# Two statistics transpositions moved from the ring of score tiles to the tail place, and the last GELU tile written twice by ScalarE

### What does this kernel compute?

```python
mod = silu(c) @ ada_w.T + ada_b            # shifts, scales and gates
h = modulate(layernorm(x))
attn = (q @ k.T) * scale; attn = softmax(where(mask, attn, -1e9))
x = x + gate_msa * ((attn @ v) @ proj_w.T + proj_b)
h = gelu(modulate(layernorm(x)) @ fc1_w.T + fc1_b, tanh form) @ fc2_w.T + fc2_b
x = x + gate_mlp * h
```

### Which lines change?

In a stage with an MLP (`m is not None`), turn 0 (the maxima of the first 24 score tiles) and turn 2 (the reciprocals of the row sums) no longer are units of the ring: TensorE transposes them into the second half of the tail. Turn 1 stays in the ring. Each of the two waits for VectorE's addition of the MLP tile that held that half, and the next use of the half waits for VectorE's copy of the transposed rows. The last of the eight GELU tiles gets its high part from a second activation on ScalarE, as the other seven do, in place of a copy on VectorE; its low part is taken one score tile earlier. The names Q_PAIR, K_PAIR and V_PAIR point to other places of the ring, so that each stage's first score tile takes the place of the queries.

```diff
-Q_PAIR, K_PAIR, V_PAIR = 2, 0, 1
+Q_PAIR, K_PAIR, V_PAIR = 0, 1, 2
 ...
-def query_units():
+def query_units(with_mlp):
 ...
-        if t == TURN0_AFTER:
+        if t == TURN0_AFTER and not with_mlp:
             units.append(("turn", 0))
-def key_units():
+def key_units(with_mlp):
 ...
-        if j == TURN2_AT:
+        if j == TURN2_AT and not with_mlp:
             units.append(("turn", 2))
 ...
 # ScalarE, gelus
-                    if alone or i < JT * HALVES - 1:
-                        nc.scalar.activation(u_hi[j][:, half * N:(half + 1) * N], src, ACT.Gelu_apprx_tanh, bias=bias)
+                    nc.scalar.activation(u_hi[j][:, half * N:(half + 1) * N], src, ACT.Gelu_apprx_tanh, bias=bias)
                     nc.scalar.activation(src, src, ACT.Gelu_apprx_tanh, bias=bias).then_inc(u_hi_ready, 1)
 ...
 # VectorE
-            def u_last_high(m):
+            def u_last_low(m):
                 i = JT * HALVES - 1
                 dve.wait_ge(u_hi_ready, JT * HALVES * (m + 1))
-                nc.vector.tensor_copy(u_hi[JT - 1][:, N:2 * N], fc1_place(i)).then_inc(u_last_hi, 1)
-            def u_last_low(m):
-                i = JT * HALVES - 1
-                dve.wait_ge(u_last_hi, m + 1)
                 nc.vector.tensor_tensor(u_lo[JT - 1][:, N:2 * N], ...)
 ...
-                    nc.vector.tensor_copy(rows[which, :], place(units, "turn", i)[which, 0:P]).then_inc(stat_t_ready, 1)
+                    src = tail_place(1) if m is not None and i != 1 else place(units, "turn", i)
+                    nc.vector.tensor_copy(rows[which, :], src[which, 0:P]).then_inc(stat_t_ready, 1)
 ...
                     if m is not None and t == 1:
-                        u_last_high(m)
-                    if m is not None and t == 2:
                         u_last_low(m)
 ...
 # TensorE: weigh, fill, and the loop over the units
                         pe.wait_ge(exp_done, 2 * TILES * n + TILES + keys_through(kt))
+                    elif kt == 0 and m is not None:
+                        pe.wait_ge(stat_t_ready, 3 * n + 3)
 ...
                         if what == "fc2":
+                            if i == TT - 1 and part == 0:
+                                pe.wait_ge(stat_t_ready, 3 * n + 1)
 ...
+                def turn(i, dst):
+                    pe.wait_ge(stat_ready, 3 * n + i + 1)
+                    nc.tensor.transpose(dst[:, 0:P], turns[i][0][:, :], ident[:, :]).then_inc(stat_turned, 1)
 ...
                         fill(i)
+                        if m is not None and i == TURN0_AFTER:
+                            pe.wait_ge(fc2_added, TT * m + TT - 2)
+                            turn(0, tail_place(1))
 ...
                         fill(TILES + i)
+                        if m is not None and i == TURN2_AT - 1:
+                            pe.wait_ge(fc2_added, TT * (m + 1))
+                            turn(2, tail_place(1))
 ...
-                    pe.wait_ge(exp_done, 2 * TILES * n + TILES + Q_EARLY_AFTER)
+                    pe.wait_ge(exp_done, 2 * TILES * n + TILES + Q_EARLY_AFTER + (m is None))
```

More of the change, by code:

```diff
@@ L352, in block_kernel @@
         u_ready = sem("u_ready")
-        u_last_hi = sem("u_last_hi")
         fc2_full = sem("fc2_full")
@@ L964, in step @@
                 due = fillers(n, m is not None)[1]
-                units = query_units() + key_units()
+                units = query_units(m is not None) + key_units(m is not None)
                 def moved_out(t):
@@ L1694, in step @@
                         fill(i)
+                        if m is not None and i == TURN0_AFTER:
+                            pe.wait_ge(fc2_added, TT * m + TT - 2)
+                            turn(0, tail_place(1))
                     elif what == "turn":
-                        pe.wait_ge(stat_ready, 3 * n + i + 1)
-                        nc.tensor.transpose(dst[:, 0:P], turns[i][0][:, :], ident[:, :]).then_inc(stat_turned, 1)
+                        turn(i, dst)
                     elif what == "key":
```

### What does the profiler show before the change?

How to read it: one execution, slowest core, us unless ns; L and a number is a source line. 1 busy time by engine, 2 the same in 40 slices (tenths; PEclk the granted TensorE clock), 3 DMA queues, 4 the chain that set the end, 5 groups by cost and what they waited for, 6 DMA issues and landing times.

```text
span 2146.7 us, 25771 instructions
## 1 busy us (share of the span) xinstructions
PE 2029.5 (95%) x9184; PEld 1320.2 (61%) x9184; DVE 1174.3 (55%) x1684; ACT 1502.0 (70%) x2210; POOL 480.7 (22%) x377
## 2 busy tenths in 40 slices
PE   7898988999999999999999999999999999998999
PEld 6544535475665747566574766747566574655887
DVE  5856739276382728558363474926528272555224
ACT  4788877688485777868668486878848577587322
POOL 2131110140212113153210302254121210232120
PEclk9999998899999999999999999999999999999999
DMA  5623200351303105072220303128030310404111
GB/s 177 176 70 80 58 30 1 87 169 60 103 18 71 36 21 150 22 178 88 86 78 22 103 21 86 65 72 215 21 99 9 75 45 21 132 22 103 60 39 59
DMA packets 65131, 162.53 MB, mean 76 GB/s; under 512 B 9429, under 2 KB 12005, under 8 KB 62215
## 3 DMA queue, kind: packets, MB, share of 16 engines
q1 hardware_dynamic: 65034, 161.26, 26.8%
HBM read 94.99 MB, written 14.70 MB: 51 GB/s over the span
## 4 chain that ended last, share of the span: by engine, by line
PE 71%; DVE 13%; ACT 8%; issue 4%; DMA 1%; SPq 1%; POOL 0%; DVEq 0%; ACTq 0%; POOLq 0%
PE pair L1705 13%; PE tail L1613 12%; PE tail L1466 9%; DVE neg_max L1309 8%; PE pair L1423 7%; PE tail L1423 7%; PE pair L1446 6%; PE pair L1691 6%; PE pair L1466 4%; ACT pair L979 4%; PE pair L1491 3%; ACT probs L996 2%; SPq L460 1%; DVE attn_acc L1193 1%; PE pair L1407 1%
## 5 line engine op out<-in xcount | busy, mean ns | idle before, releaser
L979 ACT ACTIVATE pair<-pair,neg_max 128x1024 f32<-128x1024 f32 x512 | 557.5, 1089 | 109.0 <-DVE neg_max L1309 107.3
L1309 DVE TENSOR_REDUCE neg_max<-pair 128x1 f32<-128x1024 f32 x512 | 604.3, 1215 | 44.3 <-PE pair L1691 42.6
L996 ACT ACTIVATE probs<-pair 128x1024 f32<-128x1024 f32 x512 | 494.4, 1021 | 86.0 <-PE pair L1705 53.0
L1691 PE MATMUL pair<-k_st,q_st 97*128 97x512 f32 x896 | 295.4, 414 | 32.8 <-ACT pair L979 30.3
L1705 PE MATMUL pair<-q_st,k_st 99*128 99x512 f32 x896 | 278.4, 423 | 18.4 <-ACT probs L996 12.4
L1705 PEld LDWEIGHTS pair<-q_st,k_st 99*128 99x128 f32 x896 | 149.5, 188 | 206.2 <-ACT probs L996 139.2
L1613 PE MATMUL tail<-probs,v_tok 128*32 128x512 f32 x2048 | 271.4, 608 | 2.3 <-ACT probs L996 2.3
L672 POOL TENSOR_TENSOR w_lo<-w_in,w_hi 128x512 fp32r<-128x512 f32 x128 | 162.3, 1287 | 477.0 <-ACT w_hi L887 291.2
L1691 PEld LDWEIGHTS pair<-k_st,q_st 97*128 97x128 f32 x896 | 160.5, 191 | 111.6 <-ACT pair L979 73.7
L687 POOL TENSOR_TENSOR qkv_lo<-qkv_in,qkv_hi 128x512 fp32r<-128x512 f32 x48 | 61.5, 1297 | 728.8 <-DVE qkv_hi L1147 588.7
L1351 DVE TENSOR_TENSOR attn_ch<-tail,den_bc 128x512 f32<-128x512 f32 x32 | 22.1, 691 | 334.6 <-PE tail L1613 334.0
(11 more groups left out here) (156 smaller groups left out, 3256.4 us busy)
## 6 DMA issues: line engine op xcount, KB each, us to landing
w_in<-in_wfc SPq DMA_DIRECT2D x16, 1026.0 KB, 4.9
w_in<-in_wfc SPq DMA_DIRECT2D x64, 256.0 KB, 3.0
q_st<-q_hi SPq DMA_DIRECT2D x112, 128.0 KB, 2.4
k_st<-k_hi SPq DMA_DIRECT2D x112, 128.0 KB, 2.4
qkv_in<-in_wqkv SPq DMA_DIRECT2D x16, 769.5 KB, 4.5
attn_acc<-in_x SPq DMA_DIRECT2D x4, 2048.0 KB, 9.1
mlp_acc<-in_fc_b SPq DMA_DIRECT2D x4, 2048.0 KB, 16.0
q_st<-q_lo SPq DMA_DIRECT2D x56, 128.0 KB, 2.4
```

The costliest lines, as they stand in the source:

```text
L979: nc.scalar.activation(dst[:, :], dst[:, :], ACT.Exp, bias=neg_max[:, t:t + 1], accum_out=den[:, t:t + 1]).then_inc(exp_done, 1)
L996: nc.scalar.activation(probs[:, (kt % 2) * HG + h, :], place(units, "key", j)[:, :], ACT.Exp).then_inc(exp_done, 1)
L1309: nc.vector.tensor_reduce(neg_max[:, t:t + 1], place(units, "score", t)[:, :], AX_X, ALU.max, negate=True).then_inc(neg_max_ready, 1)
L1691: last = nc.tensor.matmul(dst[:, half * N:(half + 1) * N], stacks(n)[0][0:MAX_ROW, h, qt * P:(qt + 1) * P], stacks(n)[1][0:MAX_ROW, h, hal ...
```

### How fast was the old version?

| | before |
|---|---|
| time, median of 3 runs | 2149.52 us (2145.78 to 2150.05) |
| the profiled execution, its time | 2148.47 us |
| the profiled execution, its span | 2146.7 us |
| TensorE (PE) matmul busy | 2029.5 us (95%) |
| ScalarE (ACT) busy | 1502.0 us (70%) |
| VectorE (DVE) busy | 1174.3 us (55%) |
| GpSimd (POOL) busy | 480.7 us (22%) |
| granted TensorE clock, mean | 0.987 |

### Faster or slower?

Faster: a run takes 1.0% less time than it did.

The changed kernel takes 2129.62 us (median of 4 runs, 2125.09 to 2134.05) against 2149.78 us of the kernel before (4 runs): ratio 0.990, 95% interval 0.9881 to 0.9918. That is 20.2 us less. A second set of four runs, in another session, gave 2128.90 us against 2147.89 us, ratio 0.9904 (0.9886 to 0.9921).

What follows compares the result with a forecast made beforehand. It took TensorE as busiest but sharing its pace with ScalarE's exponentials and VectorE's row maxima. Per-stage terms summed to 12 x (0.6 + 0.6 - 0.2) = 12 us of 2149.5, with about 1 us from roles: 2137 us, range 2125 to 2147.

Steps and rivals of the forecast that it cites:

- the turned roles: At stage starts: the changed roles of the ring places only move waits, about 1 us in all.
- First transposition: Moved from ring to tail in the twelve MLP stages: the last four row maxima come about 0.6 us earlier per stage.
- the feared way to a slower kernel: TensorE's wait for VectorE's addition outweighs the place; with the extra activation 0.5 us lost per stage, 2156 us; slower 0.06.
- Third transposition: Transposition of the denominators out of the ring: first weighting starts at 1026.9 instead of 1027.54, 0.6 us gained per stage.
- GELU part: At the first exponentials: ScalarE's added 0.69 us activation and VectorE's dropped 0.68 us copy cancel, up to 0.2 us lost per stage.

### Why was the prediction right, and where its sum was off?

The forecast was 2137 us, 12.5 us less than before; the kernel came out 20.2 us faster, inside the forecast range of 2125 to 2147. The direction and the main mechanism held, one term had the wrong sign, another was too small, and a third, about 1 us for the turned roles, could not be confirmed. The range was wide enough for these misses.

**Main cause: two ring places given back.** Score and key tiles go through a ring of three places, and a place comes free only when ScalarE has exponentiated the tile in it. The first of the three transpositions of row statistics took one of the places at a point where TensorE has no filler work between it and the next score tile, so that tile came late, and VectorE, which takes the row maxima, starved twice, 0.33 and 0.32 us. With that transposition alone back in the ring one stage, measured in every run, took 123.50 us instead of 122.70, and with nothing but an empty place there 123.49. So it is the place that costs 0.8 us in a stage, not what stands in it, how long it is held, or when TensorE gets to it. The third transposition, alone back in the ring, cost 0.65 us in that stage (123.35 us); no run left an empty place for it, so the place and the transposition in it are not told apart there. These three runs also used another order of the ring's places, but that order is not the cause, as each delay appeared only where its own place was taken. The last four row maxima began 3.27 us behind the maximum of score tile 26 with the first transposition in the ring and 3.28 us with the empty place, but 2.51 us with the third transposition there. The first weighting began 3.39 us behind its pair of key tiles with the third transposition in the ring, but 2.73 us with the first. Over 12 stages the gains seen around the two transpositions, about 0.8 and 0.6 us, make 12 x (0.8 + 0.6) = 17 us of the 20.2.

The Trainium skill, "Trainium Kernel Development and Optimization", Best Practices, says that consistent bubbles can mean that SBUF or PSUM ran out. By that rule the trace agrees: the two bubbles on VectorE (0.33 and 0.31 us) stand in the stage where the ring skips an empty PSUM place and are gone in the changed kernel's.

**First transposition, size.** The prediction gave 0.6 us, and 0.8 us was measured. It had the transposition, now in the tail place, wait for VectorE's addition, and the score tile start about 0.4 us behind the addition's end. In the trace of the changed kernel the transposition started 0.06 us behind the end of the addition (1009.27 + 0.68 = 1009.95) and the score tile 0.08 us behind the start of the transposition: the transposition's 0.33 us row overlaps the score's. So the score tile started 0.14 us behind the addition's end, about 0.25 us sooner than predicted, which is the size of the miss. TensorE did wait 0.74 us for the addition, 9.5 us over the 12 stages, which was the feared way to a slower kernel. It cost nothing net in the stage: in the kernel before, TensorE idled 0.24 us ahead of the transposition and 0.81 us ahead of the score tile behind it, 1.05 us together, and now it idles the 0.74 us alone.

The Trainium skill, "PSUM — Partial Sum Buffer", Engine vs sequencer instructions, says that matmuls start and complete in program order. The trace agrees: the score tile, whose place ScalarE had freed at 1009.46, started only at 1010.09, behind the transposition.

**Third transposition.** It was predicted that the weighting of the values, which follows, starts 0.6 us sooner and keeps the gain. Measured were 0.58 us between the traces at the weighting's start, and 0.65 us in the stage's length with this transposition alone put back: the gain stayed to the stage's end.

**GELU part: the step that failed.** The last GELU tile gets its high part from a second activation on ScalarE instead of a copy on VectorE. The prediction said that the later first exponential and VectorE's lost copy "cancel, with up to 0.2 us lost per stage". Measured in the same stage: 0.38 us gained when this part is added last (123.08 to 122.70 us), 0.55 us when it is added alone to the kernel before (124.52 to 123.97 us); with it alone the kernel took 2145.05 us against 2149.18 us, 4.1 us faster. The first exponential did start 0.57 us later (2.75 instead of 2.18 us behind the first score tile). Against that delay the prediction had one wait of 0.28 us in numbers. In the kernel before, the copy and the low part stood ahead of the second and the third row maximum, and ScalarE idled 0.28 us and then 0.52 us: its first four exponentials started 1.48, 1.73 and 1.12 us apart. With the part alone they start 1.10, 1.09 and 1.09 us apart. That is 1.05 us less, so the fourth starts 0.48 us sooner in spite of the delay. The part also takes the low part one score tile earlier; what the copy and this move are worth each was not tested.

**Turned roles.** The change also lets each stage's first score tile take the place of the queries, predicted as about 1 us gained. With this alone changed in the kernel before, and one more exponential waited for ahead of the next stage's early query product, the ratio was 1.0001 (0.999 to 1.0012), and the stage took 124.56 us against 124.52. A gain of 1 us is within that error, and nothing shows it. Another order can cost: with the one used when either transposition went back into the ring, one score tile in the first four stages waited 4.3 to 4.7 us for the low part of the normalized activations, against 0.2 us in the changed kernel.

**Sum.** With the measured terms it is 12 x (0.8 + 0.6) + 12 x 0.38 = 21.4 us, against 20.2 us between the medians. Over the 12 stages the two profiles of the changed kernel show 20.9 and 17.9 us less than the profile of before. Not every stage gains the same: in one of them, which opens the third sequence, the two profiles show gains of only 0.6 and 0.2 us, and why was not tested.

### What carries over to other kernels?

Where several engines pass tiles through a small ring, a short side job in the ring can cost by the place it takes, not by its duration: a 0.3 us transposition cost 0.8 us where TensorE had no filler work behind it. Look for a buffer whose owner is done about then, even if the engine has to wait for it (0.74 us here): compare that wait with what the place would have cost, not with zero. And when work moves from one engine of such a loop to another, follow the loop until it runs smoothly before pricing the move: here the first exponential started 0.57 us later, but the fourth 0.48 us sooner.

### What did the runs show of the hardware?

A 128x128 transposition has a row of 0.33 us in the profile, but the matmul behind it starts 0.08 us after the transposition's start (1010.01 and 1010.09).

Two profiles of the same changed kernel differ by 5.3 us in span (2132.3 and 2127.0), while one and the same stage inside a sequence took 122.75 and 122.70 us. The larger part of the difference, 3.1 us, lies in the 12 stages with an MLP (1509.13 against 1506.07 us), at a granted clock of 1.00 in both; its cause was not looked for. Another 2.0 us lie in the first four stages, 422.67 against 420.65 us, where the mean granted clock was 0.94 in one and 0.96 in the other:

```profile
0.00:422.67 422.67, 376.31 (x1660) 214.48 (x1661) 253.29 (x367) 313.78 (x450) 72.21 (x60) 0.94 0.30 84
```

So a part worth 5 us in all is better read from such a stage, to about 0.05 us; the whole-kernel medians confirm its sign and its rough size.

The load of the activation table between GELU and the exponential took 1.28 us, in front of the stage's first exponential, and from the end of the last GELU to that exponential 1.31 us passed (1097.31 to 1098.62). The Trainium skill, "ScalarE: Activation LUTs", What ACT_TABLE_LOAD costs, gives about 1283 ns for the load itself and about 2.66 us for a switch with its drain. The trace agrees on the load; for the whole switch it shows the 1.31 us.
